# An adaLN transformer block on eight cores: who issues the attention reloads, and where the attention steps of the first token half stand

## The chip, the cores and the metric

The kernel is one program that runs on the 8 cores of one Trainium2 chip. Each core works on its own 1,024 of the 8,192 tokens and reads the same weights; the cores exchange nothing. The time is the device time in microseconds of the slowest core. Three timed runs of the kernel before gave 3231.04, 3251.91 and 3738.02 us; the median is 3251.91. The last one is a disturbed run, in which cores were held at a lower clock.

## The reference, cut to what matters

One transformer layer on x of shape 8192 x 2048. Attention here is not over tokens: per token, the 16 heads of one half of Q and K attend to each other (a 32 x 32 score matrix per token), the two halves of heads are subtracted, and each head's output is normalised.

```
mod = silu(c) @ wmod                    # six vectors of 2048: sa ca ga sb cb gb
h   = layernorm(x) * (1 + ca) + sa
q, k = split(h @ Wq.T) * SCALE, split(h @ Wk.T)        # 32 heads of 64
v   = h @ Wv.T                                          # 16 heads of 128
att = softmax(q . k over the 32 heads of the same token)
diff = att[first 16] - lam * att[last 16]
out = diff @ v
out = out * rsqrt(mean(out*out, over 128) + 1e-5) * (1 - LAM_INIT)
x   = x + ga * (out @ Wo.T + bo)
h   = layernorm(x) * (1 + cb) + sb
x   = x + gb * ffn(h)       # ffn: quantised input, ternary weights scaled by mean|w|,
                            # silu(gate) * up, Hadamard transform over 8192, down
```

The ternary quantisation of a weight matrix needs the mean of its absolute values, so each of the 192 tiles of the three FFN matrices is read once for its mean ("M" tiles) and again when it is used.

## The kernel before, in words

Everything is fp32 in memory; products of Q, K, V and Wo are made of three bf16 matmuls (high x high, high x low, low x high). All weights come through a ring of four 1 MB buffers, filled by SyncE in the order of the list `ring_order`: W tiles (projection weights), G tiles (modulation), M tiles (means), F tiles (FFN). A tile's consumer frees its buffer, and only then the next load starts. ScalarE turns a W tile into its bf16 high part (L812), VectorE makes the low part (L1610); ScalarE takes the means with an Abs and an accumulator (L817, followed by a read of the accumulator).

Every engine runs its own list of instructions in program order and waits on semaphores; there is no scheduler. The stages are:

1. Layernorm, modulation, and the first three Q tiles (until about 215 us).
2. Projection steps s = 3 to 31 of Q and K (L1207), 96 matmuls of 128x512 each. ScalarE evicts the two halves of the step before (L846), takes the means of the step, and stores the result to `qscr` and `kscr` in memory (L825).
3. 64 V blocks of 48 matmuls of 128x256 (L1281), two to an eviction (L856) and a store to `vscr` (L834). Between them stand four groups of scores (L1307), each after a reload of 4 MB of Q and K (`Q2`, `K2`, L862) out of `qscr` and `kscr`; VectorE and ScalarE do the softmax. A group may be loaded when the scores before have read the buffers.
4. Attention steps j = 0 to 31 (16 for each half of the 1,024 tokens). A step is: `av(j)` on TensorE, four matmuls of `diff` with the reloaded V (L1327), which need the block-diagonal `bdg` (VectorE, L1694) and the V tile `vgr(u)`, u = j // 2, reloaded in 512 KB out of `vscr` (L868), three buffers; Square on ScalarE (L938) into `SQV`; the sum over 128, the affine step and the reciprocal on VectorE (L1713, L1715, L1717); a root on ScalarE (L932); the scaling on VectorE (L1724) into `outs(j)`; the transposes `tr(j)` on TensorE (L1338); the copy to bf16 on ScalarE (`a_hi`, L924) and the rest on VectorE (`a_lo`, L1703). There are four PSUM banks for av and two for tr. The transposes lag four steps behind. Steps 0 to 11 stand inside V blocks 58 to 63 (one per 24 matmuls), steps 12 to 20 between the last V block and Wo with six means among them, steps 21 to 31 inside the first Wo blocks.
5. 32 Wo blocks u of 48 matmuls of 128x512 (L1398), the first 16 for the first token half. ScalarE evicts each with the bias (L1007), VectorE adds the residual (L1768), GpSimd stores the result (`x2scr`, L678). The residual of the first half is loaded by ScalarE (L991, two loads of 2 MB).
6. The FFN (L1438 on TensorE), the Hadamard transform and the down projection (L1500), until 3244 us.

## Time and profile before

| what | value |
|---|---|
| median of three runs | 3251.91 us |
| profiled execution | 3246.24 us |
| its span on the slowest core (5) | 3244.3 us, granted clock 0.953 |
| spans of all cores | 3203.5 to 3244.3 us |
| TensorE busy (matmul) | 3064.8 us, 94% |
| VectorE busy | 1769.5 us, 55% |
| ScalarE busy | 1317.4 us, 41% |
| GpSimd busy | 152.2 us, 5% |
| moved by DMA | 850.73 MB, 262 GB/s in the mean |

The profile is taken on the slowest core of one execution. Busy time leaves out register, branch, semaphore and DMA-issuing instructions. The row for an instruction gives its start and its duration; durations of neighbours on one engine overlap a little, so the step from one start to the next is the better measure. DMA issues stand on the queue of the engine that issues them (ACTq, SPq), and an issue of several microseconds means that the engine was held by it. A share of DMA near 1 in a stretch means that the core's 16 DMA engines were always busy.

### The profile page before, as it was taken

To read this page: it belongs to the slowest core of one execution; us is meant where nothing else is said; L and a number is where in the kernel's file an instruction comes from. 1 tells how busy PE (TensorE), PEld (TensorE's weight loads), DVE (VectorE), ACT (ScalarE), POOL (GpSimd) and SP (SyncE) were. 2 spreads that over 40 slices of the span, in tenths; PEclk is the share of its full clock that TensorE was granted. 3 is DMA by queue.
4 is the path that set the end of the run, shared out by engine and by line. 5 is a ranking of instruction groups with operands and counts; after the bars stand their busy time and mean duration, and the time that the engine had idled before them with its cause. 6 is when DMAs were issued, how large, how long until landed. Compare 5 with 4: busy or idle time off the path is not lost.

```text
span 3244.3 us, 49027 instructions; the slowest of 8 cores (3203.5 to 3244.3 us)
## 1 busy us (share of the span) xinstructions
PE 3064.8 (94%) x19204; PEld 1761.2 (54%) x19204; DVE 1769.5 (55%) x1812; ACT 1317.4 (41%) x1246; POOL 152.2 (5%) x224
## 2 busy tenths in 40 slices
PE   6889999999899997899999999999999997989999
PEld 1234444444688886544444444444444443868888
DVE  4433332323133335654657876577577597988751
ACT  4233333323345544555866555455555412101100
POOL 0000000000000000000001120011011010000000
PEclk7779999999999998899988999999999999999999
DMA  8689897979989986759997888789889763776854
GB/s 277 232 275 320 282 319 252 319 238 322 272 256 289 281 286 186 249 205 322 307 314 271 284 285 269 253 252 320 267 276 316 249 235 115 262 244 202 268 172 147
DMA packets 192577, 850.73 MB, mean 262 GB/s; under 512 B 16480, under 2 KB 73824, under 8 KB 110816
## 3 DMA queue, kind: packets, MB, share of 16 engines
q1 hardware_dynamic: 97552, 680.06, 63.9%
q10 hardware_dynamic: 70800, 83.63, 9.6%
q0 software_dynamic: 24000, 83.90, 6.8%
q8 instruction: 157, 2.57, 0.3%
q14 instruction: 68, 0.56, 0.1%
HBM read 746.87 MB, written 100.66 MB: 261 GB/s over the span
## 4 chain that ended last, share of the span: by engine, by line
PE 72%; DMA 10%; DVE 7%; DVEq 4%; ACT 4%; issue 3%; ACTq 1%; SPq 0%; POOL 0%; POOLq 0%
PE PS L1438 24%; PE PS L1207 19%; PE PS L1281 9%; PE PS L1500 7%; PE PS L1398 6%; PE PS L1448 3%; DMA AR<-wP 2%; DMA AR<-kscr 2%; DMA AR<-uscr 1%; PE PS L1221 1%; PE PS L1307 1%; DVEq L2132 1%; ACT AR L1040 1%; DMA AR<-wmP 1%; DMA AR<-wdP 1%
## 5 line engine op out<-in xcount | busy, mean ns | idle before, releaser
L1438 PE MATMUL PS<-AR 128*128 128x512 bf16 x4096 | 919.4, 383 | 0.0
L1438 PEld LDWEIGHTS PS<-AR 128*128 128x128 bf16 (+1 forms) x4096 | 404.7, 99 | 537.1 <-issue 110.4
L1207 PE MATMUL PS<-AR 128*128 128x512 bf16 x2784 | 609.2, 382 | 10.1 <-ACT AR L846 10.1
L817 ACT ACTIVATE AR<-AR 128x2048 f32<-128x2048 f32 x192 | 373.0, 1944 | 359.2 <-DMA AR<-wgP 248.4
L1500 PE MATMUL PS<-AR 128*128 128x256 bf16 x4096 | 460.4, 276 | 30.4 <-DVE AR L2058 17.0
L1207 PEld LDWEIGHTS PS<-AR 128*128 128x128 bf16 x2784 | 274.5, 99 | 344.0 <-issue 25.8
L1610 DVE TENSOR_TENSOR AR<-AR 128x2048 bf16<-128x2048 f32 x80 | 184.2, 2303 | 490.4 <-ACT AR L812 490.3
L1500 PEld LDWEIGHTS PS<-AR 128*128 128x128 fp8e4 x4096 | 404.3, 99 | 86.1 <-issue 35.3
L1040 ACT ACTIVATE AR<-AR,ppt 128x2048 int16<-128x2048 f32 x192 | 376.5, 1990 | 55.7 <-DMA AR<-wgP 31.8
L1398 PE MATMUL PS<-AR 128*128 128x512 bf16 x1536 | 352.6, 393 | 6.5 <-ACT AR L1007 6.5
L1281 PE MATMUL PS<-AR 128*128 128x256 bf16 x3072 | 347.1, 274 | 0.0
L1281 PEld LDWEIGHTS PS<-AR 128*128 128x128 bf16 x3072 | 300.1, 99 | 37.6
L1398 PEld LDWEIGHTS PS<-AR 128*128 128x128 bf16 x1536 | 154.2, 101 | 198.0 <-issue 62.9
L1094 ACT ACTIVATE AR<-AR 128x512 f32<-128x512 f32 x128 | 80.8, 631 | 419.5 <-DVE AR L2115 419.4
L812 ACT ACTIVATE AR<-AR 128x2048 bf16<-128x2048 f32 x80 | 155.6, 1946 | 153.3 <-DMA AR<-wP 120.4
L1553 DVE SCALAR_TENSOR_TENSOR AR<-AR,CST 128x2048 f32<-128x2048 f32 x60 | 141.1, 2351 | 103.5 <-DMA AR<-wmP 100.4
L1136 ACT ACTIVATE AR<-AR 128x4096 f32<-128x4096 f32 x16 | 57.9, 3620 | 323.4 <-DVE AR L1982 319.4
L1448 PE MATMUL PS<-AR,CST 128*128 128x512 f32 x256 | 136.3, 615 | 17.0 <-DVE AR L2094 17.0
L2115 DVE TENSOR_TENSOR AR<-PS,AR 128x512 f32<-128x512 f32 x128 | 88.0, 688 | 106.5 <-PE PS L1438 106.4
L2094 DVE TENSOR_TENSOR AR<-AR,PS 128x512 f32<-128x512 f32 x128 | 87.5, 684 | 98.1 <-PE PS L1438 93.9
L1221 PE MATMUL PS<-AR 128*128 128x512 bf16 x288 | 88.3, 472 | 16.0 <-ACT AR L900 16.0
L678 POOL DMA_DIRECT2D x2scr<-AR x32 | 17.5, 545 | 1681.6 <-DVE AR L1768 1681.6
(181 smaller groups left out, 2252.9 us busy)
## 6 DMA issues: line engine op xcount, KB each, us to landing
AR<-wgP SPq DMA_DIRECT2D x128, 1024.0 KB, 9.6
AR<-wuP SPq DMA_DIRECT2D x128, 1024.0 KB, 10.0
AR<-wdP SPq DMA_DIRECT2D x128, 1024.0 KB, 9.1
AR<-wmP SPq DMA_DIRECT2D x96, 1024.0 KB, 11.1
AR<-wP SPq DMA_DIRECT2D x80, 1024.0 KB, 10.7
AR<-tD SPq DMA_DIRECT2D x64, 1024.0 KB, 6.8
AR<-uscr ACTq DMA_DIRECT2D x12, 2048.0 KB, 33.5
tD<-AR POOLq DMA_DIRECT2D x64, 256.0 KB, 8.7
```

The lines of the kernel that those rows point to most:

```text
L812: s_.activation(whi(w), ring_slot("W", w), AF.Copy).then_inc(whi_done, 1)
L817: s_.activation(sl, sl, AF.Abs, accum_out=redp[:, m:m + 1]).then_inc(mean_done, 1)
L1040: s_.activation(stage16(t), ring_slot("F", t), AF.Identity, scale=ppt[:, col:col + 1]).then_inc(conv_done, 1)
L1207: mm = t.matmul(bank, wt[:, ci * 128:(ci + 1) * 128], HH[:, half, q, ci, :], start=(k == 0), stop=(k == 47))
L1221: mm = t.matmul(bank, wt[:, ci * 128:(ci + 1) * 128], HH[:, half, q, ci, :], start=(x == 0 and ci == 0), stop=(x == 2 and ci == 15))
L1281: mm = t.matmul(vbank(b)[:, (tb % 2) * 256:(tb % 2) * 256 + 256], HH[:, tb // 4, q, ci, (tb % 4) * 128:(tb % 4) * 128 + 128], wt[:, (ci % ...
L1398: mm = t.matmul(pbk[u % 2], wt[:, ci * 128:(ci + 1) * 128], mv[:, ci * 512:(ci + 1) * 512], start=(k == 0), stop=(k == 47))
L1438: mm = t.matmul(bank[:, :], w[:, ci * 128:(ci + 1) * 128], H2Q[h][:, ci * 512:(ci + 1) * 512], start=(ci == 0), stop=(ci == 15))
L1448: t.matmul(pbk[hbn(n)], hadt, vt(n), start=True, stop=True).then_inc(had_done, 1)
L1500: mm = t.matmul(pbk[i % 4][:, 0:256], w[:, kk * 128:(kk + 1) * 128], zpart(qi, g, c)[:, x * 256:(x + 1) * 256], start=(c == 0 and g == 0 a ...
L1553: v.scalar_tensor_tensor(acc, w, cfm[:, ci:ci + 1], acc, op0=ALU.mult, op1=ALU.add).then_inc(gemv_done, 1)
L1610: v.tensor_tensor(wlo(w), ring_slot("W", w), whi(w), op=ALU.subtract).then_inc(wlo_done, 1)
```

## The change

The diff does five things.

- The reloads of Q and K (K first), the 16 reloads of V and the two residual loads of the first half leave ScalarE's queue and are issued by GpSimd, each behind its own waits, in one list ahead of and between the x2 stores.
- An attention step sums on ScalarE: four Squares of 128x128, each with an accumulator, then a drain, then the root with scale and bias; VectorE only takes the reciprocal and scales. The step's work on each engine is no longer split over two steps.
- The transposes lag two steps behind instead of four.
- All 16 steps of the first half stand inside V blocks 58 to 63, one per 16 matmuls; steps 16 to 31 stand inside the first Wo blocks. Nothing stands between V and Wo. W tiles 48 and 49 are converted within V blocks 60 to 63.
- The six M tiles that were between V and Wo are spread: one more in projection steps 1, 9, 17 and 25, and one more in Wo blocks 11 and 13.

```diff
@@ ring order
-        if s % 4 == 3:
+        if s % 4 == 3 or s % 8 == 1:
             ring_order.append(("M", nm))
             nm += 1
...
+        if b >= 30:
+            ring_order.append(("W", b + 18))
...
-    ring_order += [("W", 48), ("W", 49)]
-    for j in range(6):
-        ring_order.append(("M", nm))
-        nm += 1
-    WO_MEANS = [(1 if u < 10 else 2) for u in range(32)]
+    WO_MEANS = [(1 if u < 10 else 3 if u in (11, 13) else 2) for u in range(32)]
@@ places of the steps
-    NAVIN = 12
-    AV_IN = {(58 + j // 2, 24 * (j % 2)): j for j in range(NAVIN)}
+    NAVIN = 16
+    AV_IN = {(58 + j // 3, 16 * (j % 3)): j for j in range(NAVIN)}
+    TR_IN = {(63, 16): 14, (63, 32): 15}
...
+    def lagged(j):
+        return [j - 2] if j % 16 >= 2 else []
@@ GpSimd
+        def qk_load(i):
+            for j, (dst, src) in enumerate(((K2, kscr), (Q2, qscr))):
+                if i == 0 and j == 0:
+                    for d in range(3):
+                        g.wait_ge(qks_done[d], 32 * (11 if d < 2 else 10))
+                elif i == 0:
+                    g.wait_ge(mvsum_done, 12)
+                elif j == 0:
+                    g.wait_ge(score_done, 2 * i)
...
+        def vg_load(u):
+            if u == 0:
+                g.wait_ge(score_done, 8)
+                for d in range(3):
+                    g.wait_ge(vs_done[d], 16 * (10 if d < 1 else 9))
+            elif u == 8:
+                for d in range(3):
+                    g.wait_ge(vs_done[d], 16 * (11 if d < 2 else 10))
+            if u >= 3:
+                g.wait_ge(av_done, 2 * (u - 3) + 2)
...
+        for i in range(4):
+            qk_load(i)
+        for u in range(9):
+            vg_load(u)
+        for part in range(2):
+            xp_load(part)
+        for u in range(9, 11):
+            vg_load(u)
+        un = 11
         for u in range(32):
+            while un < 16 and 2 * (un - 3) + 1 in [j for w in range(u + 1) for j in AV_AT[w]]:
+                vg_load(un)
+                un += 1
             x2_spill(u)
@@ ScalarE
+        def av_slot(j):
+            ms = rmst[:, (j % 4) * 4:(j % 4) * 4 + 4]
             rr = rmst[:, 80 + (j % 4) * 4:84 + (j % 4) * 4]
-            s_.wait_ge(rms_rcp, j + 1)
-            s_.activation(rr, rr, AF.Sqrt, scale=(1.0 - LAM_INIT) ** 2).then_inc(rms_sqrt, 1)
-
-        def av_slot(j):
             s_.wait_ge(av_done, j + 1)
...
+            for x in range(4):
+                s_.activation(SQV[:, x * 128:(x + 1) * 128],
+                              pbk[2 + j % 4][:, x * 128:(x + 1) * 128], AF.Square,
+                              accum_out=ms[:, x:x + 1])
+            s_.drain()
+            s_.activation(rr, ms, AF.Sqrt, bias=ppt[:, 12:13],
+                          scale=1.0 / (128.0 * (1.0 - LAM_INIT) ** 2)).then_inc(rms_sqrt, 1)
+            for i in lagged(j):
+                a_hi(i)
@@ TensorE, inside a V block
                         av(j)
-                        if j >= 4:
-                            tr(j - 4)
+                        for i in lagged(j):
+                            tr(i)
+                    if (vb, k) in TR_IN:
+                        tr(TR_IN[(vb, k)])
@@ TensorE, between V and Wo
-        for j in range(NAVIN, AVX):
-            av(j)
-            tr(j - 4)
-
```

The places that matter, as the programs order them. On TensorE, at the end of V: L1281 is a V matmul, L1327 av, L1338 a transpose, L1398 a Wo matmul. Before:

```order
L1281 MATMUL PS<-AR 128x256 x24
L1327 MATMUL PS<-AR 128x128 x4
L1338 MATMUL PS<-CST,AR 128x128 x4
L1327 MATMUL PS<-AR 128x128 x4
L1338 MATMUL PS<-CST,AR 128x128 x4
...
L1398 MATMUL PS<-AR 128x512 x24
```

The pair of L1327 and L1338 stands nine times between V and Wo. Now (V is L1291, av L1337, the transpose L1348, Wo L1406):

```order
L1291 MATMUL PS<-AR 128x256 x16
L1337 MATMUL PS<-AR 128x128 x4
L1348 MATMUL PS<-CST,AR 128x128 x4
L1291 MATMUL PS<-AR 128x256 x16
L1348 MATMUL PS<-CST,AR 128x128 x4
L1291 MATMUL PS<-AR 128x256 x16
L1348 MATMUL PS<-CST,AR 128x128 x4
L1291 MATMUL PS<-AR 128x256 x16
L1337 MATMUL PS<-AR 128x128 x4
L1406 MATMUL PS<-AR 128x512 x24
L1337 MATMUL PS<-AR 128x128 x4
L1406 MATMUL PS<-AR 128x512 x24
```

The nine pairs are gone from the joint; one av group (step 16) is left between the last V matmul and the first Wo matmul, and the transposes of steps 14 and 15 stand in the last V block.

On ScalarE at the same place. Before, from the last mean inside the V stage on (L817 mean, L856 V eviction, L938 Square, L932 root, L924 copy, L812 W conversion):

```order
L817 ACTIVATE AR,redp<-AR 128x2048
L856 ACTIVATE AR<-PS 128x512
L834 DMA vscr<-AR 128x2x256
L938 ACTIVATE AR<-PS 128x512
L932 ACTIVATE rmst<-rmst 128x4
L924 ACTIVATE AR<-PS 128x16x32
L812 ACTIVATE AR<-AR 128x2048
L868 DMA AR<-vscr 128x8x128
L938 ACTIVATE AR<-PS 128x512
L868 DMA AR<-vscr 128x8x128
L932 ACTIVATE rmst<-rmst 128x4
L924 ACTIVATE AR<-PS 128x16x32
```

Now (L870 mean, L961 copy, L909 V eviction, L865 W conversion, L971 Squares, L975 root):

```order
L870 ACTIVATE AR,redp<-AR 128x2048
L961 ACTIVATE AR<-PS 128x16x32 x2
L909 ACTIVATE AR<-PS 128x512
L887 DMA vscr<-AR 128x2x256
L865 ACTIVATE AR<-AR 128x2048
L971 ACTIVATE AR,rmst<-PS 128x128 x4
L975 ACTIVATE rmst<-rmst,ppt 128x4
L971 ACTIVATE AR,rmst<-PS 128x128 x4
L975 ACTIVATE rmst<-rmst,ppt 128x4
L870 ACTIVATE AR,redp<-AR 128x2048
```

The reloads of `vscr` have left this list; the store of the last V block stays in it, and the conversion after it is that of W tile 50. They are on GpSimd, whose list ahead of the first x2 stores is now:

```order
L748 DMA AR<-kscr 64x4096 x2
L748 DMA AR<-qscr 64x4096 x2
...
L763 DMA AR<-vscr 128x8x128 x9
L774 DMA AR<-xT 128x8x512 x2
L763 DMA AR<-vscr 128x8x128 x3
L677 DMA x2scr<-AR 128x512 x2
```

The ninth reload of V, the one that needs the last V block's store, stands directly ahead of the two residual loads, and reloads ten to twelve behind them.

## Rows read from the trace of the kernel before

**Rows 1.** Timeline of TensorE, a late V block: start us, us, engine, line, matmuls.

```profile
1261.78 1.06 PE L1327 MATMUL PS<-AR 128*128 128x128 f32 x8
1262.67 0.60 PE L1338 MATMUL PS<-CST,AR 128*128 128x128 f32 x4
1263.11 2.78 PE L1281 MATMUL PS<-AR 128*128 128x256 bf16 x24
1265.73 1.06 PE L1327 MATMUL PS<-AR 128*128 128x128 f32 x8
```

**Rows 2.** Timeline between V and Wo, then DMA issues with size and median to landing.

```profile
1266.72 0.37 ACTq L834 DMA_DIRECT2D vscr<-AR  x1
1273.94 0.37 ACTq L868 DMA_DIRECT2D AR<-vscr  x1
1283.88 8.74 ACTq L868 DMA_DIRECT2D AR<-vscr  x1
1320.21 6.35 PE L1398 MATMUL PS<-AR 128*128 128x512 bf16 x24
...
AR<-vscr ACTq DMA_DIRECT2D x16, 512.0 KB, 5.6
AR<-xT ACTq DMA_DIRECT2D x2, 2048.0 KB, 26.2
```

**Rows 3.** Stretches: length, busy us of the engines, granted clock, DMA share, GB/s.

```profile
1217.00:1266.00 49.00, 47.06 (x426) 43.25 (x425) 29.41 (x59) 21.22 (x41) 0.00 (x0) 1.00 0.44 133
1266.00:1320.00 54.00, 22.87 (x120) 20.77 (x119) 31.06 (x53) 27.85 (x44) 0.00 (x0) 0.67 0.90 289
...
1431.00:1442.00 11.00, 11.00 (x56) 5.34 (x55) 4.94 (x5) 5.54 (x7) 0.54 (x1) 1.00 0.61 223
...
1462.00:1473.00 11.00, 11.00 (x52) 5.00 (x51) 4.34 (x4) 6.90 (x7) 0.54 (x1) 1.00 0.96 323
```

**Rows 4.** Waits of TensorE, 840 to 1320 us: total us, times, longest.

```profile
PE PS L1338 <- DVE AR L1703: 33.0, 10, 7.7
PE PS L1307 <- DMA AR<-kscr: 12.5, 2, 9.6
```

**Rows 5.** Reloads of K: issue, the two waits of the scores, landings.

```profile
862.07 2.35 ACTq L862 DMA_DIRECT2D AR<-kscr  x2
891.07 1.47 PE L1307 MATMUL PS<-AR 64*32 64x32 f32 x64 [9.60 <-DMA AR<-kscr]
1066.60 1.48 PE L1307 MATMUL PS<-AR 64*32 64x32 f32 x64 [2.95 <-DMA AR<-kscr]
...
kscr<-AR ACTq DMA_DIRECT2D x2, 256.0 KB, 4.1
...
AR<-kscr ACTq DMA_DIRECT2D x8, 1024.0 KB, 25.8
```

**Rows 6.** Timeline of TensorE in the later Wo blocks.

```profile
1593.59 11.32 PE L1398 MATMUL PS<-AR 128*128 128x512 bf16 x48 [3.70 <-ACT AR L1007]
```

**Rows 7.** Timeline at the first full projection step.

```profile
219.66 1.91 ACT L817 ACTIVATE AR<-AR 128x2048 f32<-128x2048 f32 x1 [4.12 <-DMA AR<-wgP]
225.10 75.25 PE L1207 MATMUL PS<-AR 128*128 128x512 bf16 x325 [10.14 <-ACT AR L846]
```

**Rows 8.** GpSimd's store of a clipped tile: duration ns min/median/max.

```profile
L683 POOL DMA_DIRECT2D tG<-AR x32: 540/540/1477, 1699.8 to 1831.2; - x32
```

**Rows 9.** Timeline of ScalarE, one attention step and a mean.

```profile
1262.99 0.60 ACT L938 ACTIVATE AR<-PS 128x512 f32<-128x512 f32 x1 [2.97 <-PE PS L1327]
1263.48 0.20 ACT L932 ACTIVATE rmst<-rmst 128x4 f32<-128x4 f32 x1
1263.58 0.59 ACT L924 ACTIVATE AR<-PS 128x512 bf16<-128x512 f32 x1
1264.06 1.91 ACT L817 ACTIVATE AR<-AR 128x2048 f32<-128x2048 f32 x1
1265.86 0.20 ACT L817 ACTIVATION_READ_ACCUMULATOR AR<-AR 128x1 f32 x1
```

More of the change, by code:

```diff
@@ L495, in build_program @@
     u0 = max(u for u in range(32) if AV_AT[u]) + 1
-    for x in range(4):
-        TR_TAIL[u0 + x] = 28 + x
+    for x in range(2):
+        TR_TAIL[u0 + x] = 30 + x
+    def lagged(j):
+        return [j - 2] if j % 16 >= 2 else []
     LNV0 = {17: (0,), 18: (1, 2), 19: (3,), 20: (4,), 21: (5,), 22: (6,), 23: (7,), 24: (8,),
@@ L856, in v_evict @@
             s_.activation(vev(b), vbank(b), AF.Copy).then_inc(vev_done, 1)
-        def qk_load(i):
-            for j, (dst, src) in enumerate(((Q2, qscr), (K2, kscr))):
-                for par in range(2):
-                    wp = 2 * i + par
-                    s_.dma_start(
-                        out=dst[64 * par:64 * par + 64, :],
-                        in_=src[wp * 256:(wp + 1) * 256, :].rearrange("(d a) x -> d (a x)", a=4)
-                    ).then_inc(qk_ld[2 * j + par], 16)
-        def vg_load(u):
-            s_.dma_start(
-                out=vgr(u).rearrange("p (g e) -> p g e", e=128),
-                in_=vscr.rearrange("t (j e) -> (t j) e", e=128)[
-                    u * 1024:(u + 1) * 1024, :].rearrange("(g p) e -> p g e", p=128)
-            ).then_inc(vg_ld[u % 3], 16)
         def sm_exp(i, hb):
@@ L960, in act_prog @@
             if b in SMB:
[L961 to L963 removed]
                 sm_exp(*SMB[b])
             if b >= 29:
[L966 removed]
+                for j in range(6 * (b - 29), min(6 * (b - 28), NAVIN)):
                     av_slot(j)
[L968 to L977 removed]
+                    if b >= 30 and j % 6 == 0:
+                        w_hi(18 + b)
+                    if j % 6 == 3:
+                        for x in range(VB_MEANS[b]):
+                            mean(m)
+                            m += 1
+            else:
+                for j in range(VB_MEANS[b]):
+                    mean(m)
+                    m += 1
             if 1 <= b < 28:
                 v_spill(b - 1)
+        a_hi(14)
+        a_hi(15)
         v_evict(31)
         v_spill(31)
[L982 to L1000 removed]
         def wo_bias(u):
@@ L1367, in ln_step @@
                 mm.then_inc(fbc_done, 1)
-        for j in range(NAVIN, AVX):
-            av(j)
-            tr(j - 4)
         for u in range(32):
             h = u // 16
-            if AV_AT[u]:
-                av(AV_AT[u][0])
-                tr(AV_AT[u][0] - 4)
+            for j in AV_AT[u][:1]:
+                av(j)
+                for i in lagged(j):
+                    tr(i)
             if u in TR_TAIL:
@@ L1396, in pe_prog @@
                             av(j)
-                            tr(j - 4)
+                            for i in lagged(j):
+                                tr(i)
                     mm = t.matmul(pbk[u % 2], wt[:, ci * 128:(ci + 1) * 128],
@@ L1750, in dve_prog @@
             if b >= 29:
-                for j in range(4 * (b - 29), 4 * (b - 28)):
+                for j in range(6 * (b - 29), min(6 * (b - 28), NAVIN)):
                     av_slot(j)
-        av_slot(12)
-        w_lo(48)
-        av_slot(13)
-        w_lo(49)
-        for j in range(NAVIN + 2, AVX):
-            av_slot(j)
+                    if b >= 30 and j % 6 == 1:
+                        w_lo(18 + b)
+        a_lo(14)
+        a_lo(15)
         def x2_make(u):
```

105 lines of the change are left out of this document (31 added, 74 removed).

## The prediction

> **What bounds the kernel now.** I read the granted clock and span of the cores first (one program on eight cores, the slowest sets the time), then the waits of TensorE over the stage that the edits touch, then the timeline around each wait, and last the table of stretches for the DMA share. The profiled execution took 3246.24 us; the three timed runs have their median at 3251.91, so the sum below, made against 3246, stands 6 us under the median.
>
> TensorE is the bound almost everywhere, so what counts is where it stands still. In the touched stage there are two such places. The first is the joint between the last V block and the first Wo block: the last V matmuls start at 1263.11 [rows 1] and the first Wo matmul at 1320.21 [rows 2]. V ends at about 1265.7 (24 matmuls after 1263.11, where the next AV starts), so the joint is **54.5 us** long, and TensorE only does nine AV groups and nine transposes in it; 22.87 us of busy time in a 54 us stretch, at a granted clock of 0.67 [rows 3]. Most of the rest is the wait of the transpose line for VectorE, 33.0 us in ten times [rows 4]. VectorE is not slow there: it waits for ScalarE, whose queue is itself held when it issues a V reload behind two 2 MB residual loads (8.74 us in one issue) [rows 2]. The second place is the reload of Q and K: 9.60 us before the first scores and 2.95 us before the third group [rows 5].
>
> The stretches also tell what is to be had later: at 1431 the DMA share is 0.61, from 1462 it is 0.96 at 323 GB/s [rows 3], and TensorE still waits at 1593 for ScalarE [rows 6]. From there on the ring of weight tiles is the bound, up to the first FFN units. A microsecond won before 1452 is kept, since the ring only follows; a tile added there is paid.
>
> **Part 1, one more weight-mean tile in projection steps 1, 9, 17, 25.** In step 1 TensorE waits 10.14 us for the eviction that ScalarE makes after its means and the next W tile [rows 7]. The new tile stands in the ring ahead of that W tile and its Abs ahead of the eviction. At 323 GB/s a tile of 1.05 MB takes 3.25 us; **+3.4 us**, and 0 to +5. In steps 9, 17 and 25 it follows a stretch in which the ring is held by the modulation sums, and the eviction is several us ahead of its use; I cost them at 0. If that cover were gone, each would cost another 3.3.
>
> **Part 2, Q and K reloads by GpSimd, K first.** Before, the issue of K stands at 862.07 on ScalarE, behind the eviction of the second V block, and the scores start at 891.07, 29 us later [rows 5]. The last store to kscr took 4.1 us to land [rows 5] and left at about 846, so GpSimd may issue K at 851 and Q when the last modulation sum is done, around 854. That is 8 to 11 us earlier, but into a queue of the same DMA engines, which then also move three ring tiles; the bytes are the same. I take 8 of the 9.60, and the whole 2.95 of the third group, since there the issue no longer stands behind ScalarE's work: **-11 us** (bounds: -12.5, all waits gone, and +10, if GpSimd's loads take a third longer than the 25.8 us of K's [rows 5] and the other groups begin to wait too). The nearest rows for the issue itself are GpSimd's own stores, 0.54 us, at most 1.48 [rows 8]; the long ones follow a clip of int16 data on VectorE. In the V stage VectorE works on fp32 with two inputs, so I take 0.8 us for 1024 pieces. The Trainium skill (SBUF — State Buffer, the box on the "DVE blocks DMA" trap) speaks against this change: GpSimd writes the descriptors through a port that some VectorE modes lock, and a load issued there waits until VectorE is done. If the long row were the rule here, every reload would leave 0.7 us later and only the one of part 4 would be paid, +0.7 us in the sum instead of 0.
>
> **Part 3, sixteen AV steps among the last six V blocks.** One AV group takes 0.89 us of TensorE (1261.78 to 1262.67), one transpose group 0.44 (to 1263.11), 24 V matmuls 2.62 (to 1265.73) [rows 1]. Before, these blocks hold 12 AV and 8 transpose groups, now 16 and 16: 4 x 0.89 + 8 x 0.44 = **+7.1 us**. A step now comes after 16 matmuls: 1.75 + 0.89 + 0.44 = 3.08 us per step, against 3.95.
>
> Can the others follow? Per step ScalarE did one Square of 128x512 (0.60), a root of 128x4 (0.20) and the copy (0.59) [rows 9]. Now it does four Squares of 128x128 with an accumulator each, the root and the copy. No row shows such a piece. Its bounds are the 0.20 of the smallest and the 0.60 of the 128x512 one plus the 0.20 of an accumulator read, 0.20 to 0.80 [rows 9]; by length it is near the small one: 0.20 + 124/508 x 0.40 = 0.30, overlapping its neighbour by 0.1, plus 0.1 of the read, so 0.3 each. A step is then 1.2 + 0.1 + 0.2 + 0.5 = 2.0 us. Six steps are 12, and with them go one eviction (0.6), one mean (1.91 + 0.20 [rows 9]), one W conversion (1.9) and gaps of about 1: 17.6 us against 6 x 3.08 = 18.5. ScalarE is 95% full, so each mean or conversion pushes one step late and TensorE pays some 1 us for it. VectorE loses the reduction and the affine step and has 2.2 us per step. I take **+2 us** of new waits (-2, the present ones gone; +9, if a piece costs 0.45: 2.6 us a step, 21.2 against 18.5, over two and a half groups of six, and some latency). The Trainium skill (ScalarE: Activation LUTs, What ACT_TABLE_LOAD costs) prices an ACTIVATE at 186 ns plus 0.833 ns per element with 93 ns of overlap; an estimate from it is 0.2 us a piece without the read, which would bring the new waits to about 1.
>
> **Part 4, the joint.** What stood in it is gone, but a serial chain replaces it. V's last eviction (0.6) and its store issue (0.4), the landing of the store (7.2 us in the trace, 1266.72 to 1273.94 [rows 2]; less traffic now, I take 4), the issue on GpSimd (0.8), the landing of the ninth V reload (median 5.6 [rows 2]), the AV group (0.9): 12.3, say **12.5 us** instead of 54.5, so **-42 us**. Bounds: 9 (landing times of 2.5 and 4) and 20 (7.2 and 9 us). Queued behind the waiting GpSimd are the residual loads, the reloads for steps 18 to 21 and every x2 store; ScalarE's next AV step and its mean wait for TensorE in that time, so the ring rests too.
>
> **Part 5, what is late next.** Reload ten, needed by the AV group ahead of the second Wo block, now stands behind the 4 MB of residual in one queue. Before, those two landed in 26.2 us at the median [rows 2], issued within 6 us of each other, beside the ring's own tiles. Now they start some 7 us after V ends, with two ring tiles beside them: 6.3 MB at 0.3 MB per us are 21 us, so the reload lands at +30, and TensorE needs it at 12.5 + 11.5 + 1 = +25: **+5 us** (0 to +20). Wo also takes the steps from there: 16 AV and 16 transpose groups instead of 11 and 15, 5 x 0.89 + 0.44 = **+4.9 us**. Two mean tiles more, at Wo blocks 11 and 13: the first falls where the DMA share is 0.61, the second where it is 0.96 [rows 3]: **+4 us** (0 to +6.5). Steps 16 to 31 have half a block or more between an AV group and its transpose, so the shorter lag of two is hidden by 24 Wo matmuls; without them it would cost some 3 us a step.
>
> **Sum.** +3.4 - 11 + 7.1 + 2 - 42 + 5 + 4.9 + 4 = -26.6. From 3246 that is 3219.6; since the median of runs lies some us above, I say **3221 us**, 0.9% below. This is inside the 2% (65 us) that a measurement of this kernel can tell from no change. The forecast's own range is 3208 to 3234.
>
> **Rivals.**
> *ScalarE sets the pace of the last V blocks.* For: 17.6 of 18.5 us are planned full, with no room for the drain and semaphores. Against: the piece is near the short rows. Price: the +9 bound instead of +2, and W tiles 48 and 49 are then converted later, +4: 3232.
> *The joint only changes its cause (slower than before).* The place is TensorE's AV group 16 and then 18, both behind one GpSimd queue. If the store lands as slowly as 15 us, the reload in 16, the joint is 35 us; if the residual pair takes the 26.2 us of rows 2 one after the other, 52 us, reload ten comes at about +80 and TensorE stands 30 us more in Wo. That is 22.5 + 25 on the sum: 3268, 16 to 22 us above before. It decides from 27 us of extra landing time. Against it: the DMA share before the joint is only 0.44 [rows 3].
> *The ring takes the gain back.* If TensorE does not set the start of the saturated stretch but the tiles do, the 25 us are lost until the FFN and only the two tiles remain: 3246. Against it: 0.61 at 1431.
> *Everything is hidden* (no wait at the tenth reload, tiles free, short landings): 3204.
>
> **How the numbers follow.** Forecast 0.50, ScalarE 0.17, the joint slower 0.11, the ring 0.10, everything hidden 0.12. The range reaches from the hidden case to the ring's with the spread of the median: 3198 to 3252; it leaves out the slow joint and a little of each tail. Beyond 2% faster (under 3187) needs more than all bounds at once, 0.04; slower (over 3317) needs a queue that stalls altogether, 0.03; within, 0.93.
>
> **What would show it.** Part 1: the wait before the first full projection step grows from 10.1 to 13 or 14 us. Part 2: waits for kscr and qscr under 3 us in all. Part 3: AV groups 3.1 us apart in the last V blocks, ScalarE near full, transpose waits of few us. Part 4: one wait of 10 to 12 us of an AV group for a vscr load after the last V matmul, and under 15 us from V's end to Wo's start. Part 5: a second such wait in the second Wo block, and a saturated DMA until 1600. It is wrong if the pieces with accumulator start over 0.45 us apart, if the loads by GpSimd land much later than ScalarE's did, or if Wo starts earlier and the first FFN unit does not.

## The result and the profile after

Ten runs of the changed kernel have their median at **3217.06 us** (lowest 3210.59), ten of the kernel before, taken beside them, at 3234.06 us. The ratio is **0.9945, 95% interval 0.9928 to 0.9963**: a gain of 17.8 us, between 12 and 23, inside the 2% band. In some executions the cores of one die are held at a lower clock and the time is some per cent longer: ratios compare executions without that, and where one die of a profile was so held, only the other is read. The forecast of 3221 with 3198 to 3252 holds the time. The *difference*, though, was forecast as -26.6 us (0.9918) against a base of 3246, and the base itself measured 3234. The two misses nearly cancel in the time, so its nearness to the forecast is in part luck. So the question behind the prediction is where some 9 us of the expected gain are.

TensorE still carries the kernel. First the cores of the profiled execution (3212.97 us), then the first part of its page.

```profile
core 3: 3188.8 us, clock 0.973
core 6: 3211.4 us, clock 0.970
...
PE 3008.9 (94%) x19015; PEld 1748.4 (54%) x19204; DVE 1742.3 (54%) x1749; ACT 1341.7 (42%) x1470; POOL 176.4 (5%) x258
```

ScalarE gained instructions (1246 before, 1470 now) and 24 us of busy time, VectorE lost 63 instructions and 27 us.

The late V blocks, to be held against [rows 1]: timeline of TensorE on core 6 (start us, us, engine, line, matmuls).

```profile
1227.97 1.06 PE L1337 MATMUL PS<-AR 128*128 128x128 f32 x8
1228.87 0.60 PE L1348 MATMUL PS<-CST,AR 128*128 128x128 f32 x4
1229.30 1.91 PE L1291 MATMUL PS<-AR 128*128 128x256 bf16 x16
1231.05 1.06 PE L1337 MATMUL PS<-AR 128*128 128x128 f32 x8
```

An AV group, a transpose group, 16 V matmuls, and the next AV group 3.08 us after the last, with nothing in brackets: no wait. ScalarE in the same stretch, to be held against [rows 9]:

```profile
1229.72 0.28 ACT L971 ACTIVATE AR<-PS 128x128 f32<-128x128 f32 x1 [0.54 <-ACT AR L909]
1229.89 0.19 ACT L971 ACTIVATION_READ_ACCUMULATOR AR<-PS 128x1 f32 x1
1229.98 0.27 ACT L971 ACTIVATE AR<-PS 128x128 f32<-128x128 f32 x1
...
1230.93 0.30 ACT L975 ACTIVATE rmst<-rmst,ppt 128x4 f32<-128x4 f32 x1
1231.13 0.58 ACT L961 ACTIVATE AR<-PS 128x512 bf16<-128x512 f32 x1
1231.61 1.90 ACT L865 ACTIVATE AR<-AR 128x2048 bf16<-128x2048 f32 x1
```

A Square with its accumulator read starts 0.26 us after the one before; from the first Square to the next work of the queue (the conversion of a W tile) it is 1.89 us for a whole step.

The place between V and Wo, to be held against [rows 2], from three engines' timelines and the page's part on DMA issues:

```profile
1265.44 0.60 ACT L909 ACTIVATE AR<-PS 128x512 f32<-128x512 f32 x1 [1.21 <-PE PS L1291]
1266.12 0.37 ACTq L887 DMA_DIRECT2D vscr<-AR  x1
...
1269.05 0.88 POOL L763 DMA_DIRECT2D AR<-vscr  x1 [29.36 <-DMA vscr<-AR]
1269.92 1.76 POOL L774 DMA_DIRECT2D AR<-xT  x2
1271.66 1.76 POOL L763 DMA_DIRECT2D AR<-vscr  x2
...
1276.86 2.05 PE L1337 MATMUL PS<-AR 128*128 128x128 f32 x8 [11.57 <-DMA AR<-vscr]
1279.12 5.78 PE L1406 MATMUL PS<-AR 128*128 128x512 bf16 x23 [0.22 <-issue]
...
1297.23 2.05 PE L1337 MATMUL PS<-AR 128*128 128x128 f32 x8 [6.25 <-DMA AR<-vscr]
```

Eviction, store, 2.93 us until GpSimd issues, 7.81 us until the AV group, then Wo: the serial chain of the prediction. The second bracket, 6.25, is the tenth reload, issued at 1271.66 behind the two loads of residual and used 25.6 us later; on the other cores this wait is 0.9 to 4.8 us (3.3 in the mean of all). No issue held GpSimd for more than 0.88 us, where one had held ScalarE for 8.74.

Waits of TensorE from 190 to 1700 us (total, times, longest), the four longest and the transposes', to be held against [rows 4]:

```profile
PE PS L1337 <- DMA AR<-vscr: 19.2, 3, 11.6
PE PS L1215 <- ACT AR L899: 15.2, 1, 15.2
PE PS L1406 <- ACT AR L1017: 8.6, 4, 2.9
PE PS L1317 <- DMA AR<-qscr: 8.1, 3, 4.3
...
PE PS L1348 <- DVE AR L1712: 1.5, 3, 0.9
```

And the reload of Q and K, which the prediction put at -11 us, to be held against [rows 5]: GpSimd's issues, the scores, and a stretch of the table (length, busy us of PE, PEld, DVE, ACT, POOL, granted clock, DMA share, GB/s).

```profile
845.86 1.20 POOL L748 DMA_DIRECT2D AR<-kscr  x2 [845.16 <-DMA kscr<-AR]
848.65 1.02 POOL L748 DMA_DIRECT2D AR<-qscr  x2 [1.59 <-PE PS L1175]
881.41 1.51 PE L1317 MATMUL PS<-AR 64*32 64x32 f32 x64 [4.26 <-DMA AR<-qscr]
...
850.00:865.00 15.00, 15.00 (x123) 12.72 (x122) 2.98 (x6) 5.49 (x5) 0.00 (x0) 0.87 1.04 235
```

The issues do stand early, but Q is used 32.8 us after its issue, against 29 us for K before [rows 5], and the DMA engines are full all the while.

**The stages, by the median over the eight cores** (us, from the first and last instruction of TensorE's line in each; this table is worked out from the traces). "Scores wait" and the next two columns are means over the cores of TensorE's waits for Q or K, for a V reload, and for ScalarE ahead of the projections. The last column is the ratio to the kernel before as it ran on the same chip.

| kernel | V | joint | Wo | last matmul | scores wait | V reload wait | before proj. | ratio [95%] |
|---|---|---|---|---|---|---|---|---|
| before | 420.0 | 53.2 | 364.8 | 3220.7 | 10.4 | 0 | 10.4 | 1 |
| the change | 426.2 | 13.5 | 375.8 | 3190.9 | 9.1 | 14.7 | 14.2 | 0.9945 [0.9928, 0.9963] |
| a_control | 427.1 | 13.1 | 380.1 | 3197.4 | 11.6 | 14.6 | 14.9 | 0.9947 [0.9926, 0.9968] |
| b_kq_pool | 418.8 | 54.5 | 367.2 | 3221.4 | 10.7 | 1.1 | 11.8 | 1.0006 [0.9991, 1.0021] |
| b_all_pool | 421.2 | 59.9 | 369.5 | 3226.0 | 10.2 | 24.5 | 11.6 | 1.0032 [1.0016, 1.0048] |
| a_dve_sums | 438.6 | 12.5 | 379.7 | 3210.1 | 11.3 | 16.1 | 14.9 | 0.9977 [0.9959, 0.9996] |
| a_scores_later | 417.7 | 12.6 | 383.9 | 3196.6 | 2.1 | 13.8 | 14.8 | 0.9906 [0.9870, 0.9943] |
| a_wo_first | 429.5 | 0.2 | 383.6 | 3193.8 | 10.5 | 6.7 | 14.7 | 0.9917 [0.9884, 0.9950] |
| a_v_before_x | 428.1 | 11.8 | 378.9 | 3197.3 | 11.8 | 10.3 | 14.2 | none |
| a_tile_s6 | 427.4 | 12.8 | 383.5 | 3199.2 | 10.3 | 15.3 | 11.3 | 0.9941 [0.9918, 0.9964] |
| a_tiles_57 | 427.7 | 13.4 | 375.7 | 3198.6 | 9.6 | 16.3 | 14.6 | 0.9929 [0.9905, 0.9953] |
| c_two | 417.7 | 0.2 | 381.2 | 3178.2 | 2.5 | 5.4 | 14.8 | 0.9872 [0.9801, 0.9942] |
| c_four | 416.2 | 0.2 | 384.4 | 3177.6 | 2.9 | 2.9 | 12.2 | 0.9869 [0.9817, 0.9922] |

(The ratios of a_wo_first, c_two and c_four rest on two executions each.) The joint gave 40 us, V took 6 to 7 and Wo 11 to 15. The last matmul moved by 23 to 30 us where the timed ratio says 17.8. In means over the cores, which add up where medians don't, it moved by 19 us in the control and 26 in the change. One profiled execution of each stands here against a median of many, and that of the kernel before (3246.24) was itself 12 us over its median of ten.

### The profile page after: what moved, and what is told of

It is laid out like the page before. It is cut to its first block, busy times and chain, and to the rows that moved or that the text cites. A ratio compares the mean times of both kernels' runs of the same rounds, so it can differ in the third digit from the quotient of the medians.

```text
span 3211.4 us, 48922 instructions; the slowest of 8 cores (3188.8 to 3211.4 us)
## 1 busy us (share of the span) xinstructions
PE 3008.9 (94%) x19015; PEld 1748.4 (54%) x19204; DVE 1742.3 (54%) x1749; ACT 1341.7 (42%) x1470; POOL 176.4 (5%) x258
## 3 DMA queue, kind: packets, MB, share of 16 engines
q0 software_dynamic: 28640, 113.26, 10.6%
## 4 chain that ended last, share of the span: by engine, by line
PE 68%; DMA 13%; DVE 7%; DVEq 4%; ACT 3%; issue 3%; ACTq 0%; POOL 0%; SPq 0%; POOLq 0%
PE PS L1446 24%; PE PS L1215 19%; PE PS L1508 7%; PE PS L1291 7%; PE PS L1406 4%; DMA AR<-qscr 3%; PE PS L1456 3%; DMA AR<-wP 2%; DMA AR<-wdP 2%; PE PS L1317 1%; DMA AR<-uscr 1%; DVEq L2123 1%; PE PS L1229 1%; DMA AR<-wuP 1%; DMA AR<-vscr 1%
## 5 line engine op out<-in xcount | busy, mean ns | idle before, releaser
L1446 PE MATMUL PS<-AR 128*128 128x512 bf16 x4010 | 903.9, 382 | 9.6 <-ACT AR L1017 4.5
L1215 PE MATMUL PS<-AR 128*128 128x512 bf16 x2727 | 605.3, 382 | 18.7 <-ACT AR L899 15.2
L870 ACT ACTIVATE AR<-AR 128x2048 f32<-128x2048 f32 x192 | 373.7, 1949 | 384.3 <-DMA AR<-wgP 237.9
L1215 PEld LDWEIGHTS PS<-AR 128*128 128x128 bf16 x2784 | 274.5, 99 | 348.9 <-issue 25.8
L1291 PE MATMUL PS<-AR 128*128 128x256 bf16 x3072 | 349.4, 275 | 0.0
L1406 PE MATMUL PS<-AR 128*128 128x512 bf16 x1501 | 334.2, 380 | 10.6 <-ACT AR L1017 8.6
L1291 PEld LDWEIGHTS PS<-AR 128*128 128x128 bf16 x3072 | 300.6, 99 | 38.4
L1406 PEld LDWEIGHTS PS<-AR 128*128 128x128 bf16 x1536 | 150.6, 98 | 187.4 <-issue 12.7
L865 ACT ACTIVATE AR<-AR 128x2048 bf16<-128x2048 f32 x80 | 155.3, 1942 | 148.0 <-DMA AR<-wP 122.0
L1229 PE MATMUL PS<-AR 128*128 128x512 bf16 x277 | 75.8, 427 | 19.0 <-ACT AR L937 17.3
L1919 DVE TENSOR_TENSOR AR<-AR 128x1024 f32<-128x1024 f32 (+1 forms) x82 | 87.7, 1069 | 7.7 <-issue 0.4
## 6 DMA issues: line engine op xcount, KB each, us to landing
AR<-wuP SPq DMA_DIRECT2D x128, 1024.0 KB, 10.3
AR<-wP SPq DMA_DIRECT2D x80, 1024.0 KB, 10.6
```

Of the source, the lines that this page charges most:

```text
L865: s_.activation(whi(w), ring_slot("W", w), AF.Copy).then_inc(whi_done, 1)
L870: s_.activation(sl, sl, AF.Abs, accum_out=redp[:, m:m + 1]).then_inc(mean_done, 1)
L1215: mm = t.matmul(bank, wt[:, ci * 128:(ci + 1) * 128], HH[:, half, q, ci, :], start=(k == 0), stop=(k == 47))
L1229: mm = t.matmul(bank, wt[:, ci * 128:(ci + 1) * 128], HH[:, half, q, ci, :], start=(x == 0 and ci == 0), stop=(x == 2 and ci == 15))
L1291: mm = t.matmul(vbank(b)[:, (tb % 2) * 256:(tb % 2) * 256 + 256], HH[:, tb // 4, q, ci, (tb % 4) * 128:(tb % 4) * 128 + 128], wt[:, (ci % ...
L1406: mm = t.matmul(pbk[u % 2], wt[:, ci * 128:(ci + 1) * 128], mv[:, ci * 512:(ci + 1) * 512], start=(k == 0), stop=(k == 47))
```

## The experiments

The theory behind them: the gain is the joint's alone; the Q/K reload gained nothing, because the DMA engines and not the issuing queue set when it lands; the sums on ScalarE are what lets sixteen steps stand in V. The rival: GpSimd's queue gives the gain and the placement only moves work, or the Q/K reload did gain and something else in V took it back.

**The change once more, as a control.** Nothing but a blank line is added.

> The changed kernel itself on this chip, as the measure for the others: 0.9945 of before, 15 to 20 us less.

It measured 0.9947 [0.9926, 0.9968], the same as the first time. Its stages show how far one profile is from another: Wo 380.1 against 375.8, V 427.1 against 426.2.

**Only the Q/K reloads by GpSimd, everything else as before.**

```diff
+        for i in range(4):          # GpSimd, ahead of its x2 stores
+            qk_load(i)
-            if b == 1:              # ScalarE
-                s_.wait_ge(mvsum_done, 12)
-                qk_load(0)
```

> The kernel before with one part of the change alone: Q and K are reloaded by GpSimd, K first, all else as it was. Theory A (the bytes set the landing, the issue only starts 8 to 11 us earlier): the wait of the first scores falls from 9.6 to 4 to 8 us, the 2.95 us of the third group to about 1, total time 3 to 6 us under before. Theory B (the place of the issue on ScalarE was the cause): all 12.5 us of waits go, and the time falls by 11 to 13 us. Theory C (loads issued by GpSimd are slower): waits of 12 us or more.

Issues of GpSimd and the first scores, on core 7:

```profile
842.11 1.20 POOL L749 DMA_DIRECT2D AR<-kscr  x2 [841.41 <-DMA kscr<-AR]
844.38 1.02 POOL L749 DMA_DIRECT2D AR<-qscr  x2 [1.07 <-PE PS L1170]
...
881.35 1.48 PE L1310 MATMUL PS<-AR 64*32 64x32 f32 x64 [9.62 <-DMA AR<-qscr]
```

Q is used 37.0 us after its issue, the wait is 9.62, as long as the 9.60 before [rows 5]. Ratio 1.0006 [0.9991, 1.0021]: between 3 us of gain and 7 us of loss, where 11 us of gain were summed. This is the term that failed, taken alone. None of the three recorded theories holds: the waits neither fell to 4 to 8 us nor went away, nor did they grow to 12 (10.7 in the mean over the cores).

**All reloads by GpSimd, attention steps where they were.**

```diff
+        for i in range(4):          # GpSimd; the same lists as in the change,
+            qk_load(i)              # V reloads 12 and 13 directly behind 10 and 11
...
-                vg_load(j // 2 + 3) # ScalarE: all of qk_load, vg_load, residual
```

> The kernel before with all reloads (Q, K, V, first residual) issued by GpSimd, the attention steps, their sums and the tiles where they were. If ScalarE being held by its DMA issues (8.7 and 7.0 us) made the joint long: the joint between V and Wo falls from 52 to 36 to 40 us and the time by 15 to 20 us together with Q and K. Rival (the chain over two engines per step and the lag, and the reload after the last V store, make the joint): it falls by at most 5 us.

GpSimd's issues in the joint and TensorE's longest wait, on core 4:

```profile
1268.83 1.75 POOL L775 DMA_DIRECT2D AR<-xT  x2
1270.57 0.88 POOL L764 DMA_DIRECT2D AR<-vscr  x1
...
1309.76 2.05 PE L1341 MATMUL PS<-AR 128*128 128x128 f32 x8 [23.90 <-DMA AR<-vscr]
```

ScalarE is free now, and its share of the joint's waits falls: TensorE waits 17.7 us for VectorE's part of a step (mean over the cores) instead of 32.3. But the reload issued at 1270.57, behind 4 MB of residual in the same queue, is used 39 us later, and 23.9 of them are a wait. The joint is 59.9 us, longer than the 53.2 before, and the kernel is slower: 1.0032 [1.0016, 1.0048]. Moving the issues by itself turns one wait into another. Of the two expectations the rival is the nearer, and the joint still grew where that had it shrink by up to 5 us. No run has the changed placement with the reloads left on ScalarE, so what the queue gives in that placement is not shown.

**The sums back on VectorE, in the changed placement.**

```diff
-            for x in range(4):
-                s_.activation(SQV[:, x * 128:(x + 1) * 128], ..., AF.Square,
-                              accum_out=ms[:, x:x + 1])
-            s_.drain()
+            s_.activation(SQV, pbk[2 + j % 4], AF.Square).then_inc(avsq_done, 1)
+            s_.wait_ge(rms_sum, j + 1)      # VectorE: tensor_reduce of SQV into ms
```

> The change with one piece undone: in all AV steps ScalarE squares 128x512 at once (0.60 us in the trace before) and VectorE reduces it (0.685 us) as before; placement and queues stay changed. Theory (the sums on ScalarE are what lets 16 steps run 3.07 us apart): VectorE then has 0.69 + 0.69 + 0.68 + 0.18 = 2.24 us a step and 1.2 us a mean tile, with one ScalarE-VectorE round trip more in each step's chain, which two steps of lag just do not hold: 3 to 10 us of transpose waits on VectorE in the V stage, V 430 to 436 instead of 426 to 427. Rival (the placement alone does it, and ScalarE gains 4 x 0.25 - 0.60 = 0.4 us a step back): V 425 to 427, transposes wait under 3 us, total as the change's (ratio to before 0.994 to 0.995).

The waits of TensorE on core 3:

```profile
PE PS L1349 <- DVE AR L1713: 7.6, 6, 2.5
```

V is 438.6, 11.5 us above the control, and the transposes wait 8.4 us for VectorE (mean over the cores) instead of 1.5. The ratio falls back to 0.9977 [0.9959, 0.9996]. So some 10 of the 17.8 us hang on the sums of ScalarE, in the difference of two ratios that are each uncertain by 6 to 7 us. The theory's size was right for the waits and too small for V: 4.6 us of the 11.5 are not in the waits for VectorE. ScalarE also waits inside its own slot here, which the kernel before avoided by splitting a step over two slots, so the experiment prices sums on VectorE in this form of the step.

**The scores one V block later.**

```diff
-    S0 = (5, 19, 33, 47)
+    S0 = (6, 20, 34, 48)
```

> The changed kernel with each of the four groups of scores one V block (5.35 us) later. Theory A (the reload of Q and K lands 42 us after the V stage begins whatever the engine that issues it, since the DMA engines are full): the wait for qscr, 8 to 14 us on a core, falls by about 5 us, and the V stage shortens from 427 to 422 us. Rival (the reload is late because of its place behind other work, and would be later again): no fall. Time: 4 to 5 us under the changed kernel, ratio about 0.993.

On core 0:

```profile
913.44 1.47 PE L1317 MATMUL PS<-AR 64*32 64x32 f32 x64 [2.54 <-DMA AR<-qscr]
```

The waits for Q fall from 11.6 to 2.1 us (means), V from 427.1 to 417.7: the whole 9 us of the failed term, obtained by moving the *use* and not the issue. That is more than the 5 us expected: the use moved by 5.35 us in every group, and on core 0 the control waits in three groups and this kernel in one. Wo is 3.8 us longer. The ratio is 0.9906 [0.9870, 0.9943], and its interval overlaps the control's.

**Two mean tiles fewer in the stretch of the Q/K reload.**

```diff
-    VB_MEANS = [2 if b < 28 else 1 for b in range(32)]
+    VB_MEANS = [1 if b < 2 else 2 if b < 28 else 3 if b == 28 else 1 for b in range(32)]
```

> The changed kernel with one mean tile less in each of the first two V steps and two more in V step 28. The issue of Q and K stays where it is. Theory A (they land when the bytes in flight are moved): two tiles of 1.05 MB are 6.5 us, so the scores start 5 to 7 us earlier and the wait for qscr falls by that; the V stage shortens by 4 to 6 us. Theory C (GpSimd's queue is slow by itself, whatever the traffic): the wait stays within 2 us.

There is no ratio, and cores 4 to 7 alone are read. The waits of core 5, and the part of SyncE's queue (the ring) in what the DMA engines did from 850 to 880 us:

```profile
PE PS L1317 <- DMA AR<-qscr: 10.6, 3, 8.5
...
q1 hardware_dynamic: 284, 2.06, 34.5%
```

Cores 4 to 7 wait 9.2, 10.6, 14.7 and 5.6 us for Q, 10.0 in the mean, against 11.6 in the control: within the 2 us of theory C and not the 5 to 7 us of theory A. The number of ring tiles planned there is not what sets the landing. The ring moved 2.06 MB beside the reload in these 30 us, where it moved 2.56 MB in the change (below): half a megabyte less, not the two tiles of 2.1 MB. That the ring refills its four buffers with the next tiles instead is the likely reading. Theory C's own reason, a GpSimd queue that is slow by itself, does not fit the DMA share, which is 1.00 to 1.02 from 850 to 880 us: the engines were busy, with the reload for the greater part.

**Reloads ten and eleven ahead of the residual** (`u` = 9 and 10).

```diff
-        for part in range(2):
-            xp_load(part)
         for u in range(9, 11):
             vg_load(u)
+        for part in range(2):
+            xp_load(part)
```

> The changed kernel with V reloads ten and eleven issued by GpSimd ahead of the two residual loads instead of behind them. Theory (the wait of 6.2 us in the second Wo block is reload ten behind 4 MB in one queue): that wait goes, the one in the joint (11.6) stays, the Wo stage shortens by 4 to 6 us, less up to 3 us for the residual landing later. Rival (the DMA engines are full, so the order does not matter): the wait moves to the first use of the residual and Wo stays as long.

On core 0, GpSimd's issues and the joint's AV group:

```profile
1276.02 2.63 POOL L763 DMA_DIRECT2D AR<-vscr  x3 [29.32 <-DMA vscr<-AR]
1278.64 1.76 POOL L774 DMA_DIRECT2D AR<-xT  x2
1281.36 2.04 PE L1337 MATMUL PS<-AR 128*128 128x128 f32 x8 [9.07 <-DMA AR<-vscr]
```

The wait in the second Wo block is gone on all cores, and the reload of the joint is used 5.3 to 6.2 us after its issue instead of 5.1 to 8.3 in the control. The waits for V reloads fall by 4.3 us in the mean, but Wo is only 1.2 us shorter, not 4 to 6, and the last matmul stands where the control's does (3197.3 and 3197.4). There is no ratio.

**The first Wo block ahead of AV step 16.**

```diff
-        while jn < 32 and len(AV_AT[u]) < 2 - u % 2:
+        while u >= 1 and jn < 32 and len(AV_AT[u]) < 2 - u % 2:
```

> The changed kernel, but no attention step stands ahead of or in the first Wo block: steps 16 to 31 begin with the second Wo block. Theory (what is left of the joint and the wait in the second Wo block are both the landing of V reloads, nothing else is late): the 11.6 us wait goes, the 6.2 us one falls to under 3, joint under 2 us, time 13 to 17 us under the changed kernel (ratio to before about 0.990). Rival (the first Wo block needs something else that is late, the W tile or the last copies): the joint stays above 6 us. Second rival (the weight ring takes the gain back before the FFN): joint short, Wo longer by the same amount, time as the changed kernel.

TensorE's first Wo block, the issue of the ninth reload and the next AV group on core 5:

```profile
1270.47 10.52 PE L1406 MATMUL PS<-AR 128*128 128x512 bf16 x48
1276.24 0.88 POOL L763 DMA_DIRECT2D AR<-vscr  x1 [31.26 <-DMA vscr<-AR]
1291.18 2.05 PE L1337 MATMUL PS<-AR 128*128 128x128 f32 x8 [10.19 <-DMA AR<-vscr]
```

The joint is 0.2 us, but the chain store, issue, landing does not always fit under the 48 Wo matmuls. On this core the ninth reload, the one ahead of the residual, is used 14.9 us after its issue, and AV step 16 waits 10.19 us behind the first Wo block. Cores 0, 3, 5 and 7 wait 8 to 10 us there; the other four wait at most 1.2 us. In the mean the waits for V reloads are 6.7 us instead of 14.6, so a little over half of them went. Why the same reload is used 13 to 15 us after its issue on four cores is open. Ratio 0.9917 [0.9884, 0.9950]; Wo is 3.5 us longer than the control's.

**The mean tile of projection step 1 moved to step 6.**

```diff
-        if s % 4 == 3 or s % 8 == 1:
+        if s % 4 == 3 or s in (6, 9, 17, 25):
```

> The changed kernel with the added mean tile of projection step 1 moved to step 6. Theory (it stands in the ring ahead of the W tile for which TensorE waits): the wait before the first full projection step falls from 15.5 to between 10 and 12.5 us, the start of the projection from about 213.5 to 210, time 3 to 5 us under the changed kernel, no new wait at step 6. Rival (the wait is set by other things and only looks larger): unchanged.

The wait before the first full projection step falls from 14.9 to 11.3 us in the mean, which confirms that the tile made the wait. The ratio is 0.9941 [0.9918, 0.9964]: not distinguishable from the control. The projections take 624.9 us instead of 619.6, but that is not the tile's: the two kernels measured on the same chip as this one, with the tile still in step 1, need 626.1 (the scores later) and 623.0 us (the reloads ahead of the residual). In the kernel with four edits, measured on the chip of the kernel with two, the projections are as long as there (619.0 us), begin 1.5 us earlier and end 2.3 us earlier. So the tile is nearly free in step 6; Wo then takes the gain back.

**The two extra mean tiles moved from Wo blocks 11 and 13 to 5 and 7.**

```diff
-    WO_MEANS = [(1 if u < 10 else 3 if u in (11, 13) else 2) for u in range(32)]
+    WO_MEANS = [(2 if u >= 10 or u in (5, 7) else 1) for u in range(32)]
```

> The change with the two extra mean tiles of Wo blocks 11 and 13 moved to blocks 5 and 7, where the DMA share is lower but AV steps still stand. Theory (what those two tiles cost is the ring in its saturated stretch, 2 x 3.25 us at most): Wo 2 to 4 us shorter (374 against 376 to 380), total 2 to 4 us below the control. Rival (the saturated stretch follows the sum of bytes, wherever they stand, or the earlier place costs ScalarE and the steps as much): Wo unchanged within 2 us, total the same; if the ring is then late for the AV steps, a new wait of 2 to 3 us in Wo blocks 5 to 8.

Wo is 375.7, as in the first profile of the change and 4.4 below the control's; the wait for ScalarE's eviction (L1406) is 5.6 us in the mean, between the 8.3 of the first profile and the 3.7 of the control; the ratio 0.9929 [0.9905, 0.9953] overlaps 0.9947. It may be worth 2 to 4 us; the runs don't settle it.

**Two of these together** (Wo first, scores later).

```diff
-    S0 = (5, 19, 33, 47)
+    S0 = (6, 20, 34, 48)
-        while jn < 32 and len(AV_AT[u]) < 2 - u % 2:
+        while u >= 1 and jn < 32 and len(AV_AT[u]) < 2 - u % 2:
```

> The change with two of the earlier single edits together: the first Wo block goes ahead of AV step 16 (no joint), and the scores start one V block later. Alone the first gave a median stage sum 3 to 8 us shorter, the second took Q/K waits from 9 to 11 us to 2.1. Theory (both waits are independent and TensorE's start of the saturated stretch decides): V 414 to 419, joint under 1, Wo 384 to 388, total 8 to 14 us below the control, ratio to before 0.989 to 0.992. Rival (what is won ahead of Wo is handed back in Wo by the ring, as Wo grew by 4 to 8 us in each single edit): ratio no better than 0.991 to 0.993, Wo 390 or more.

On core 3, the place that was the joint:

```profile
1261.62 2.32 PE L1406 MATMUL PS<-AR 128*128 128x512 bf16 x10
1265.93 1.93 PE L1337 MATMUL PS<-AR 128*128 128x128 f32 x8 [1.98 <-DMA AR<-vscr]
```

V 417.7, joint 0.2, Wo 381.2, last matmul 3178.2, 19 us before the control's, where 8 to 14 were expected; ratio 0.9872 [0.9801, 0.9942]. The two waits were independent, and the ring did not take them back. AV step 16 still waits 9.3 and 11.0 us on cores 4 and 7.

**Four together** (also the reloads ahead of the residual, and the tile in step 6).

```diff
+        if s % 4 == 3 or s in (6, 9, 17, 25):
+        for u in range(9, 11):      # ahead of xp_load
+            vg_load(u)
```

> As the previous kernel, and with reloads nine and ten issued ahead of the residual, and the mean tile of projection step 1 moved to step 6. Theory (the wait for reload ten, 6 us, and 3 us of the eviction wait are then gone too): 3 to 6 us below the kernel with two edits, ratio to before 0.988 to 0.991. Rival (the ring is the bound of Wo's second half and keeps its end where it was): same as the kernel with two edits within 2 us, with a longer Wo.

Ratio **0.9869 [0.9817, 0.9922]**: its whole interval lies below that of the change, 0.9928 to 0.9963. Against the kernel with two edits it gains nothing that can be told, as the rival had it. On core 7 a new wait has come for the reload's:

```profile
1291.76 1.09 PE L1348 MATMUL PS<-CST,AR 128*128 128x128 f32 x4 [10.82 <-DVE AR L1725]
...
1287.01 0.75 DVE L1762 SCALAR_TENSOR_TENSOR AR<-AR,mvec 128x512 f32<-128x512 f32 x1 [30.60 <-DMA AR<-xT]
1290.71 0.69 DVE L1725 TENSOR_TENSOR AR<-PS,rmst 128x512 f32<-128x512 f32 x1
```

With the residual now last in GpSimd's queue, a transpose waits for VectorE's scaling (6.5 us in the mean over the cores, 1.7 on core 3 of the kernel with two edits). The last two lines show why: in VectorE's list the residual add of the first Wo block (L1762) stands ahead of the scaling (L1725), and it stood 30.60 us until the residual was there. In the kernel with two edits the same add stands 24.95 us on core 3.

## Why the prediction was right in time and wrong in one term

**Part 1 (+3.4).** The wait before the first full projection step went from 10.4 to 14.2 us (means over the cores), and moving the tile away took 3.6 of it back. Right in size: the kernels with the tile in step 1 have 14.2 to 14.9 us there, those without it there 10.4 to 12.2. That the three other tiles are hidden fits as well: the stage is 619.2 against 619.0 us.

**Part 2 (-11): the step that failed.** The prediction said "I take 8 of the 9.60, and the whole 2.95 of the third group". The issue came earlier, as it said: 7 and 10 us into V (845.86 and 848.65, V from 838.7) where it had been 16 for Q and 17 for K. The waits for Q and K stayed at 9.1 to 11.6 us in the mean over the cores, against 10.4. The edit by itself measured 1.0006, so the term is **about 0** (-3 to +7 us). The error is in the sentence "but into a queue of the same DMA engines ... the bytes are the same", which was noted and then not priced. What the queues took of the DMA engines prices it: first the kernel before from 865 to 875 us (q10 is ScalarE's queue), then the change on core 6 from 850 to 880 (q0 is GpSimd's, q1 SyncE's with the ring): packets, MB, share of the 16 engines.

```profile
DMA packets 164, 2.16 MB, mean 216 GB/s; under 512 B 32, under 2 KB 32, under 8 KB 32
q10 hardware_dynamic: 163, 2.15, 100.6%
...
q0 software_dynamic: 318, 4.19, 61.5%
q1 hardware_dynamic: 348, 2.56, 36.9%
```

The reload by itself fills all 16 engines and moves only 216 GB/s, so its 4.19 MB need some 19 us of all of them (an estimate from these rows). Before, it had the engines alone for a part of the time. Issued earlier it shared them with the ring, had 61.5% of them over 30 us, and landed no sooner, while the ring moved 2.56 MB beside it. Landing times show the same: K's went from 25.8 us [rows 5] to 16.5, but Q's from 11.9 to 31.1, and the scores need both. Taking two mean tiles out of the plan did not shorten the wait. Why the reload moves 216 GB/s at a full share, where the ring's tiles move 374 from 881 to 900, is open; it goes to 64 partitions in pieces of 16 KB, and no run changed that.

One thing that the profile was to show failed with it: "waits for kscr and qscr under 3 us in all". The kernel with the scores one block later has them at 2.1.

**Part 3 (+7.1 of work, +2 of waits).** V grew by 6.2 us (7.0 in the control, with waits for Q of its own 2.5 us longer). The new waits are 1.5 us in three pieces, the transposes' for VectorE. Steps are 3.08 us apart, as said. The Square piece was put at 0.3 us and starts every 0.26; the Trainium skill (ScalarE: Activation LUTs, What ACT_TABLE_LOAD costs) led to an estimate of 0.2 without the read, and new waits of about 1: the trace lies between the two. The rival in which ScalarE sets the pace fell; it needed 0.45 a piece. The counter-experiment shows how near the other engine was: with the sums on VectorE the same placement costs 11.5 us.

**Part 4 (-42).** The joint is 13.5 us, 39.7 less than 53.2. The chain of core 6: V ends at 1265.29, eviction until 1266.04, the store 2.93 us from issue to GpSimd's issue (4 assumed), 7.81 from there to the AV group (0.8 + 5.6 assumed; the two misses nearly cancel), and that group takes 2.05 instead of 1.06, since TensorE had stood still for 11.57 us and in the stretch the mean granted clock is 0.65 (part of it at 1.2 GHz, part at 2.4):

```profile
1266.00:1280.00 14.00, 2.92 (x11) 2.28 (x13) 2.29 (x1) 2.95 (x10) 4.38 (x5) 0.65 0.67 205
```

On GpSimd as an issuer the Trainium skill (SBUF — State Buffer, the "DVE blocks DMA" box) spoke of issues that wait while VectorE runs in some of its modes. In the stretch before the joint GpSimd issued four V reloads in 3.53 us, 0.88 each, while VectorE was busy 34.61 of 49 us with fp32 work:

```profile
1217.00:1266.00 49.00, 46.84 (x422) 43.04 (x419) 34.61 (x54) 38.32 (x153) 3.53 (x4) 1.00 0.49 171
```

The extra 0.7 us of the long row did not appear here; no run shows in which mode VectorE worked. The same line shows ScalarE at 38.32 of 49 us, against 21.22 before [rows 3]: fuller, and still not the bound.

**Part 5 (+5, +4.9, +4).** Wo grew by 11.0 us, 15.3 in the control; 13.9 were summed. The wait for the tenth reload is 6.25 us on core 6 and 3.3 in the mean (+5 assumed, and the cause is the one named: ahead of the residual it is gone). The +4 for the two tiles can't be read by itself: the waits for ScalarE's eviction were 5.1 us before, 8.3 in the change and 3.7 in the control.

The sum with Part 2 at zero is -15.6 us instead of -26.6, which is inside the measured 12 to 23. The joint rival (slower than before) was wrong for this kernel, yet its mechanism, reloads behind the residual in one queue, is what made the kernel with all reloads on GpSimd slower. The ring's rival fell too: gains ahead of Wo came through, to 19 us in the kernel with two edits.

## What to carry to other kernels

Before a load is issued earlier, read the DMA share of the stretch in which it travels. At a share of 1 an earlier issue moved the landing by nothing here, and the lever was to use the data later (one V block: 9 us). Read also what a load moves when it has the engines alone: 216 GB/s at a full share says that the load itself is the slow one. In a serial queue of loads, the small and urgent one goes ahead of the large one, and one should then look at who needed the large one. And a dependent chain of store, issue and load belongs under independent matmuls, enough of them: one block of 10.5 us took the waits for V reloads from 14.6 to 6.7 us in the mean, and on four of the eight cores the chain was 8 to 10 us longer than the block.

When a base is one profiled execution, forecast the ratio, or repeat the base: here the base was 12 us off, more than the 9 us of the sum.

## What was unexpected of the hardware

- 128x128 Squares with an accumulator start 0.26 us apart on ScalarE, each with its 0.2 us read overlapped; four of them, a root and a 128x512 copy take 1.89 us.
- The reload of Q and K as 64 partitions of 16 KB moved 216 GB/s alone and 235 GB/s with the ring, at a DMA share of 1.0 both times, and the stretch right after it 374 GB/s at the same share:

```profile
881.00:900.00 19.00, 18.59 (x314) 16.31 (x315) 1.02 (x1) 11.35 (x10) 0.00 (x0) 0.91 1.00 374
```

- An issue of 512 KB behind the two residual loads held ScalarE for 8.74 us [rows 2]; the like one took GpSimd 0.88 us.
- A 512 KB reload with the residual directly behind it was used 5.4 to 8.4 us after its issue, depending on the core, when TensorE stood and waited for it, and 13 to 15 us after it on four cores of the kernel in which a Wo block ran meanwhile. Behind the residual, it was used 19 to 26 us after its issue, and 35 to 39 us in the kernel with all reloads on GpSimd.
